# A decoder's residual stage after each context attention, pipelined over batches, and its mask product in quarters of the array

## What was changed

`residual_stage` takes the place of `after_stage`. It is written out for the four batches, without loops. TensorE transposes `attended` as it stands; the bias is a product of a row of ones with bo that opens each accumulation (four more fp32 matmuls of 1 row for each batch); two batches of projections have PSUM banks of their own; transposes and projections of later batches are placed between those of earlier ones. VectorE adds x, takes the statistics of four tiles together and works out 1/std and -mean/std; ScalarE then writes the normalised rows straight into x. GpSimd's bias additions and copies are gone.

In the masked attention each 128x128 mask product becomes two of 64x64 in different quarters of the array, so that the four products of two heads take all four quarters. For that a second copy of the transposed mask, with its halves exchanged, is loaded (two more DMAs) and converted on VectorE in the time layer.

```diff
@@ -724,8 +724,11 @@
                                             q4[half, 2 * g + pair], start=True, stop=masks is None)
                 if masks:
                     for j in range(2):
-                        last = nc.tensor.matmul(ps[:, 2 * pair + j], masks[2][:], masks[1][:, tc],
-                                                start=False, stop=True)
+                        for to in range(2):
+                            rows = (to + j) % 2 * HALF
+                            last = nc.tensor.matmul(ps[to * HALF:to * HALF + HALF, 2 * pair + j],
+                                                    masks[2][rows:rows + HALF, rows:rows + HALF],
+                                                    masks[1][rows:rows + HALF, j, tc], start=False, stop=True)
                 last.then_inc(scores_ready, 1)
 
...
-def after_stage(nc, name, x, x_t, ident, attended=None, blend=None, wo=None, bo=None,
...
-            if bo is not None:
-                pool.wait_ge(weights_loaded, 32)
-                for tt in range(TT):
-                    nc.gpsimd.tensor_tensor(x[:, tt], x[:, tt], bo_sb[:], op=ALU.add).then_inc(biased, 1)
...
-                    nc.gpsimd.tensor_copy(x[:, bass.ds(b * SC, SC)], fresh[:, par]).then_inc(kept, 1)
...
-                    if turns:
-                        act.wait_ge(att_turned, START + b)
-                        nc.scalar.activation(att[:, par], attended[:, bass.ds(b * SC, SC)], ACT.Copy)\
-                          .then_inc(att_copied, 1)
-                        act.wait_ge(att_turned, START + b + 1)
-                        act.wait_ge(projected, START + b * SC)
-                        nc.scalar.activation(att_t[:, par], ps[:, ATT:ATT + KC], ACT.Copy).then_inc(att_t_done, 1)
-                    norm.root(act, b)
-                    if out is None:
-                        act.wait_ge(x_turned, START + b + 1)
-                        act.wait_ge(stored[par], START + pair * 8)
-                        nc.scalar.activation(turned[:, par], ps[:, TURN:TURN + KC], ACT.Copy).then_inc(turned_done, 1)
...
+def residual_stage(nc, name, x, x_t, ident, attended, wo, bo):
+    TURN, OUT, KEEP = 0, 2, 6
+        wo_sb, bo_sb, ones, eps = sb("wo", [P, KC, D]), sb("bo", [1, D]), sb("ones", [1, P]), sb("eps", [P, 1])
+        att_t, y, turned = sb("att_t", [P, 2, KC, S]), sb("y", [P, 2, SC, D]), sb("turned", [P, 2, KC, S])
...
         @block.sync
         def _(sp):
+            sp.dma_start(wo_sb[:], wo.rearrange("(k p) f -> p k f", p=P)).then_inc(loaded, 16)
+            sp.dma_start(bo_sb[:], bo.rearrange("(a f) -> a f", a=1)).then_inc(loaded, 16)
             for b in range(B):
+                sp.wait_ge(x_kept, b + 1)
+                sp.dma_start(x_t[:, b * S:(b + 1) * S].rearrange("(k p) t -> p k t", p=P), turned[:, b % 2])\
+                  .then_inc(stored[b % 2], 16)
             for slot in range(2):
+                sp.wait_ge(stored[slot], 16 * (B // 2))
         @block.gpsimd
         def _(pool):
+            nc.gpsimd.memset(eps[:], LN_EPS).then_inc(ready, 1)
+            nc.gpsimd.memset(ones[:], 1.0).then_inc(ready, 1)
+        @block.tensor
+        def _(pe):
+            def turn_attended(b):
+                if b:
+                    pe.wait_ge(att_kept, b)
+                for sc in range(SC):
+                    for k in range(KC):
+                        last = nc.tensor.transpose(ps[:, TURN + k, sc * P:(sc + 1) * P],
+                                                   attended[:, b * SC + sc, k * P:(k + 1) * P], ident[:])
+                last.then_inc(att_turned, 1)
+            def way_out(b):
+                pe.wait_ge(att_kept, b + 1)
+                if b >= 2:
+                    pe.wait_ge(summed, (b - 1) * SC)
+                for sc in range(SC):
+                    to = ps[:, OUT + b % 2 * 2 + sc // 2, sc % 2 * D:(sc % 2 + 1) * D]
+                    nc.tensor.matmul(to, ones[:], bo_sb[:], start=True, stop=False)
+                    for k in range(KC):
+                        last = nc.tensor.matmul(to, att_t[:, b % 2, k, sc * P:(sc + 1) * P], wo_sb[:, k],
+                                                start=False, stop=(k == KC - 1))
+                    if sc % 2:
+                        last.then_inc(out_ready, 1)
+            def turn_normed(b):
+                if b:
+                    pe.wait_ge(x_kept, b)
+                for sc in range(SC):
+                    pe.wait_ge(normed, b * SC + sc + 1)
+                    for k in range(KC):
+                        last = nc.tensor.transpose(ps[:, KEEP + k, sc * P:(sc + 1) * P], x[:, b * SC + sc, k * P:(k + 1) * P],
+                                                   ident[:])
+                last.then_inc(x_turned, 1)
+            turn_attended(0)
+            pe.wait_ge(loaded, 32)
+            pe.wait_ge(ready, 2)
+            turn_attended(1)
+            way_out(0)
+            turn_attended(2)
+            way_out(1)
+            turn_normed(0)
+            turn_attended(3)
+            way_out(2)
+            turn_normed(1)
+            way_out(3)
+            turn_normed(2)
+            turn_normed(3)
         @block.scalar
         def _(act):
+            def keep_attended(b):
+                act.wait_ge(att_turned, b + 1)
+                if b >= 2:
+                    act.wait_ge(out_ready, 2 * (b - 1))
+                nc.scalar.activation(att_t[:, b % 2], ps[:, TURN:TURN + KC], ACT.Copy).then_inc(att_kept, 1)
+            def normalise(b):
+                part = slice(b * SC, (b + 1) * SC)
+                act.wait_ge(moments_done, (b + 1) * SC)
+                nc.scalar.activation(rstd[:, part], moments[:, part, 1], ACT.Sqrt, bias=eps[:, 0:1]).then_inc(root_done, 1)
+                act.wait_ge(scaled, 2 * b + 2)
+                for sc in range(SC):
+                    t = b * SC + sc
+                    nc.scalar.activation(x[:, t], y[:, b % 2, sc], ACT.Identity, scale=rstd[:, t:t + 1],
+                                         bias=offset[:, t:t + 1]).then_inc(normed, 1)
+            def keep_normed(b):
+                act.wait_ge(x_turned, b + 1)
+                if b >= 2:
+                    act.wait_ge(stored[b % 2], 16 * (b // 2))
+                nc.scalar.activation(turned[:, b % 2], ps[:, KEEP:KEEP + KC], ACT.Copy).then_inc(x_kept, 1)
+            keep_attended(0)
+            keep_attended(1)
+            act.wait_ge(ready, 2)
+            normalise(0)
+            keep_attended(2)
+            keep_normed(0)
+            normalise(1)
+            keep_attended(3)
+            keep_normed(1)
+            normalise(2)
+            keep_normed(2)
+            normalise(3)
+            keep_normed(3)
         @block.vector
         def _(dve):
+            for b in range(B):
+                part = slice(b * SC, (b + 1) * SC)
+                if b >= 2:
+                    dve.wait_ge(normed, (b - 1) * SC)
+                for sc in range(SC):
+                    t = b * SC + sc
+                    dve.wait_ge(out_ready, 2 * b + sc // 2 + 1)
+                    nc.vector.tensor_tensor(y[:, b % 2, sc], ps[:, OUT + b % 2 * 2 + sc // 2, sc % 2 * D:(sc % 2 + 1) * D],
+                                            x[:, t], op=ALU.add).then_inc(summed, 1)
+                for sc in range(SC):
+                    dve.wait_ge(summed, b * SC + sc + 1)
+                    nc.vector.bn_stats(stats[:, b * SC + sc], y[:, b % 2, sc]).then_inc(stats_done, 1)
+                for sc in range(SC):
+                    dve.wait_ge(stats_done, b * SC + sc + 1)
+                    nc.vector.bn_aggr(moments[:, b * SC + sc], stats[:, b * SC + sc]).then_inc(moments_done, 1)
+                dve.wait_ge(root_done, b + 1)
+                nc.vector.reciprocal(rstd[:, part], rstd[:, part]).then_inc(scaled, 1)
+                dve.wait_ge(scaled, 2 * b + 1)
+                dve.wait_ge(moments_done, (b + 1) * SC)
+                nc.vector.scalar_tensor_tensor(offset[:, part], moments[:, part, 0], -1.0, rstd[:, part],
+                                               op0=ALU.mult, op1=ALU.mult).then_inc(scaled, 1)
@@ -1322,7 +1260,7 @@
     with ExitStack() as ctx:
         sb = lambda n, shape, dt=FP32: ctx.enter_context(nc.sbuf_tensor(f"{name}_{n}", shape, dt))
         sem = lambda n: ctx.enter_context(nc.semaphore(f"{name}_{n}"))
-        rows, raw = sb("rows", [P, 2, SC, D]), sb("raw", [P, 2, SC, S], I32)
+        rows, raw = sb("rows", [P, 2, SC, D]), sb("raw", [P, 3, SC, S], I32)
         xs = sb("xs", [P, 2, KC, S + 1])
         mixed, before = sb("mixed", [P, 2, KC, S]), sb("before", [P, KC, S])
         w_sb, wo_sb, q_w_sb, q_b = sb("w", [P, 3, KC, D]), sb("wo", [P, KC, D]), sb("q_w", [P, KC, D]), sb("q_b", [P, 2])
@@ -1369,6 +1307,9 @@
             load_rows(1)
             for i, source in enumerate((mask, mask_t)):
                 sp.dma_start(raw[:, i], source.rearrange("(c p) t -> p c t", p=P)).then_inc(masks_loaded, 16)
+            for half in range(2):
```

(121 more changed lines are left out.)

## The computation

```python
scores = jnp.einsum('bhqd,bhkd->bhqk', q, k) * scale          # B 4, 16 heads of 16, 512 x 512
scores = jnp.where(mask == 0, -jnp.inf, scores)               # second layer only
attn = jax.nn.softmax(scores, axis=-1)
out = jnp.einsum('bhqk,bhkd->bhqd', attn, v)
out = out.transpose(0, 2, 1, 3).reshape(b, s, 256) @ Wo.T + bo
x = layernorm(x + out)                                        # (x - mean) / sqrt(var + 1e-5)
```

## The kernel as it stood

| what | value |
|---|---|
| median of 3 runs | 2092.06 us (2089.08 to 2092.69) |
| the profiled execution's own time | 2086.75 us |
| its span | 2084.7 us |
| TensorE, VectorE, ScalarE, GpSimd busy | 1537.4, 1170.9, 875.2, 295.9 us |
| granted TensorE clock, whole span | 0.863 |
| second context attention, 1230 to 1465 us: TensorE, VectorE, ScalarE busy | 227.34, 151.82, 135.85 us, clock 1.00 |
| residual stage of the first layer, 666 to 752 us: the same | 40.47, 23.31, 20.69 us, clock 0.65 |
| residual stage of the second layer, 1465 to 1556 us: the same | 40.69, 23.32, 23.17 us, clock 0.68 |
| masked maxima on VectorE (L822), idle before them | 81.7 us, 81.0 of it ended by TensorE's L711 |

### Its profile

How to read it: one execution, slowest core, us unless ns; L and a number is a source line. 1 busy time by engine, 2 the same in 40 slices (tenths; PEclk the granted TensorE clock), 3 DMA queues, 4 the chain that set the end, 5 groups by cost and what they waited for, 6 DMA issues and landing times. The chain is left out here.

```text
span 2084.7 us, 26302 instructions
## 1 busy us (share of the span) xinstructions
PE 1537.4 (74%) x8836; PEld 980.7 (47%) x8858; DVE 1170.9 (56%) x2242; ACT 875.2 (42%) x1096; POOL 295.9 (14%) x331
## 2 busy tenths in 40 slices
PE   7937888638887546999376279999532399999993
PEld 4622332313332325887132123333322399999993
DVE  3638885648883323111477367775122377777774
ACT  2204777205776211111433125556221366666661
POOL 0010000010001203443000100000203222222221
PEclk9967999857999667999688679999765599999997
DMA  7553330252330053775301322220024667777763
GB/s 242 213 176 57 65 75 17 81 122 47 72 67 9 21 204 93 187 178 123 111 13 48 93 44 58 51 47 17 18 73 135 188 193 216 209 213 211 216 197 91
DMA packets 197102, 233.96 MB, mean 112 GB/s; under 512 B 27152, under 2 KB 143760, under 8 KB 197008
## 3 DMA queue, kind: packets, MB, share of 16 engines
q1 hardware_dynamic: 180640, 212.04, 35.5%
q0 software_dynamic: 14304, 18.65, 5.4%
q10 hardware_dynamic: 2064, 2.10, 0.3%
HBM read 168.32 MB, written 64.01 MB: 111 GB/s over the span
## 5 line engine op out<-in xcount | busy, mean ns | idle before, releaser
L1965 PE MATMUL mx_ps<-mx_x_hi,mx_up_hi 128*128 128x256 f32 x736 | 206.9, 281 | 12.7 <-DVE mx_x_lo L2064 12.7
L822 DVE CUSTOM_DVE_ANT_0 x1a_masked<-x1a_ps,mask_q 128x512 f32<-128x512 f32 x256 | 166.5, 688 | 81.7 <-PE x1a_ps L711 81.0
L1965 PE MATMUL mx_ps<-mx_x_hi,mx_up_lo 128*128 128x256 f32 x736 | 206.7, 281 | 0.0
L1965 PE MATMUL mx_ps<-mx_x_lo,mx_up_hi 128*128 128x256 f32 x736 | 206.7, 281 | 0.0
L825 DVE TENSOR_REDUCE x0a_shift<-x0a_ps 128x1 fp32r<-128x512 f32 x256 | 164.7, 685 | 35.5 <-PE x0a_ps L711 26.8
L825 DVE TENSOR_REDUCE l0a_shift<-l0a_ps 128x1 fp32r<-128x512 f32 x256 | 164.7, 685 | 33.5 <-PE l0a_ps L711 24.7
L795 ACT ACTIVATE x1a_probs<-x1a_ps 128x1024 f32<-128x1024 f32 x128 | 124.4, 1022 | 121.9 <-PE x1a_ps L727 121.9
L795 ACT ACTIVATE l0a_probs<-l0a_ps 128x1024 f32<-128x1024 f32 x128 | 123.9, 1022 | 96.6 <-PE l0a_ps L723 94.0
L795 ACT ACTIVATE x0a_probs<-x0a_ps 128x1024 f32<-128x1024 f32 x128 | 123.8, 1022 | 72.5 <-PE x0a_ps L723 69.8
L1965 PEld LDWEIGHTS mx_ps<-mx_x_hi,mx_up_hi 128*128 128x128 f32 x736 | 139.7, 190 | 13.1 <-issue 13.1
L2056 DVE TENSOR_TENSOR mx_up_lo<-mx_staged,mx_up_hi 128x1024 fp32r<-128x1024 f32 x92 | 112.0, 1218 | 52.0 <-ACT mx_up_hi L2007 51.1
(11 more groups left out here) (342 smaller groups left out, 2961.0 us busy)
## 6 DMA issues: line engine op xcount, KB each, us to landing
mx_staged<-in_L_ffn_gate_up_w SPq DMA_DIRECT2D x184, 256.0 KB, 4.1
mx_staged<-in_L_ffn_down_w SPq DMA_DIRECT2D x46, 512.0 KB, 5.9
ee_up<-in_L_ffn_w SPq DMA_DIRECT2D x32, 512.0 KB, 4.9
x_k<-pr_x_hi SPq DMA_DIRECT2D x32, 256.0 KB
ee_down<-in_L_ffn_w SPq DMA_DIRECT2D x16, 512.0 KB, 3.8
l0a_q<-q_parts SPq DMA_DIRECT2D x32, 192.0 KB, 4.7
l0a_k<-l_k SPq DMA_DIRECT2D x32, 192.0 KB, 5.2
x0a_q<-q_parts SPq DMA_DIRECT2D x32, 192.0 KB, 4.7
```

Of the source, the lines that this page charges most:

```text
L822: nc.vector.tensor_tensor_reduce(masked[:, j], ps[:, bank], masks[0][:, sc], 1.0, LEAST, ALU.add, ALU.max, largest[:, m:m + 1]).then_inc(m ...
L1965: last = nc.tensor.matmul(ps[:, 2 * (pair % 2) + which, f * SLOTS:(f + 1) * SLOTS], w[:, par, pair, k, which, cols], x[:, par, k], start=( ...
```

## On the chip

Change in run time: -3.0%.

The changed kernel took 2025.46 us (median of 4 runs, 2021.44 to 2032.71) against 2091.32 before (4 runs): a ratio of 0.9699, 95% interval 0.9679 to 0.972. It is faster, by 66 us; the prediction was 76 us less (2016 us, range 1990 to 2045).

What follows compares the result with a forecast made beforehand. Stages follow one another, with TensorE pacing the pipelined residual stages and VectorE then limiting the masked attention's steps more. Sum: 2092 - 27 (masks) - 54 (residual stages) + 5 (time layer) = 2016 us, range 1990 to 2045.

Steps and rivals of the forecast that it cites:

- Residual stages: Both residual stages: batches pipelined at TensorE's pace, 46 to 59 us each, 21 to 34 less; 27 taken, twice, 54 off.
- half as much again for the bias products: Residual stages, each batch: a projection of 5.70 us plus half that for bias products, within about 10.7 us a batch.
- the 1.10 us for transposes: Residual stages, each batch: two groups of transposes at 1.10 us, within about 10.7 us a batch, 43 for four.
- some 30 us if its clock stays high in the denser work: Residual stages: four batches at TensorE's pace take some 30 us instead of 43 if its clock stays high.
- Masks: Masked attention: quarters overlap, a pair's mask products fall from 0.54 to about 0.3 us; about 27 us off in all.
- Time layer: Time layer: half as many mask bytes again and one more conversion add about 5 us; VectorE already waits 4.2 us.
- The contrary case: Masked attention: quarters run one behind another, costing 55 us; with weaker residual gains, 2105 us in all; slower 0.03.

## Looking back

### Why the prediction was right in its outcome, and which of its terms were off

**The main cause.** The kernel went from 2091.32 to 2025.46 us mainly since its two residual stages now work on several batches at a time: TensorE has the next batch's product ready while other engines normalise the last one. Of the 65.0 us between the two profiled executions, 46.6 come from these two stages (80.0 to 60.9 us and 79.8 to 52.3) and 20.9 from the masked attention; 8.2 are given back in the time layer, and stages that the change doesn't touch were 5.7 us shorter. What the overlap is worth was measured with a bias product of 128 rows, which keeps the granted clock high: one batch after the other the first stage took 67.0 us, overlapped 42.2, so 24.8 us, of which some 9, as an estimate, come since the overlapped stage spent less of its work at the lower clock. The bias product of one row that the change uses then gives 18.7 us back (60.9). The step from 80.0 to 67.0 us was not taken apart by runs: it holds the copy of `attended`, the bias and the copy back taken off the chain, the bias products put on it, and some 4 us of clock by the same estimate. The second stage's lengths are 79.8, 66.0, 42.5 and 52.3 us.

**Residual stages, forecast 46 to 59 us each, 27 us less.** The mechanism was right: TensorE sets the pace of the overlapped stage; it worked without a gap from 674 to 720 us of a stage that ended at 730.9. With the batches put one after the other and nothing else changed, the kernel was back at 2081.71 us and the stages at 89 us, at a lower clock than before the change; with the clock largely restored by 128 rows the stages were still 24.8 and 23.5 us longer than overlapped. The size was off, by 8 us in the first stage, which took 60.9 us and so missed its range. The term that was off is the way out (the products with Wo and the bias), 5.70 us "and half as much again for the bias products", 8.6 us a batch, which counted columns alone: it measured 12.5 us at the lower clock (675.11 to 687.59) and 6.8 at the higher. The 5.70 us were read from a way out that began at 0.50 and ended at 1.00, and the 1.10 us for transposes at 1.00, where they take 1.9 us at 0.50. Products of one row cost two things more. First, each is followed and preceded by a gap in loading weights: a tile's way out takes 1.69 us at full clock against 1.30 with a bias product of 128 rows, and 3.15 against 2.56 at 0.50, 7 to 8 us a stage. Second, with one-row products in the stream the granted clock stayed at 0.50 (1.2 GHz) for 30 us of gapless work from the first way out on in the first stage and for 14 us in the second, where the same stream with 128 rows had 1.00 after 1.2 and 2.9 us. The forecast's lower bound, "some 30 us if its clock stays high in the denser work", needed a clock that the changed kernel had only late. The Trainium skill's page "TensorE: Matmul & The Clock Gate", section "What's actually happening", says that the clock is held back by default and that activity releases it. The trace agrees for the stream of 128-row products; in the stream with one-row products, windows with TensorE busy for 4.00 of 4.00 us had 0.50 up to the late rise. With 128 rows throughout, the kernel took 1992.38 us. The moment of the rise goes with the length: six stages with overlapped batches and one-row products were profiled, in three kernels, and took 52.2 to 53.2 us where the clock rose 14 us after the first way out began, 59.5 and 60.9 where it rose after 29 and 30; the two with 128 rows took 42.2 and 42.5. It probably spreads the kernel's time too, whose runs lie 11 us apart, against 3 us with 128 rows.

**Masks, forecast 27 us.** The reason was right: four quarters run side by side. The products of a pair hold TensorE for 0.35 us instead of 0.54, and a step went from 3.74 to 3.36 us, which is 0.38 x 64 = 24 us. With the same small products placed in two quarters only, they held TensorE for 0.55 us, and the stage took 290.4 us, longer than the 286.7 before the change. The Trainium skill's page "TensorEngine Tiling (Array Packing)", section "Available Configurations", lists a configuration of four 64x64 tiles, and the trace agrees: four products in four quarters end 0.41 us after the first began. Some 3 us of the difference between 24 and the measured 20.9 lie in the first steps: the granted clock was still 0.50 in the first two, and the third way into the values began 10.4 us after the first, where it had been 8.3 us before the change.

**Time layer, forecast 5 us more, measured 8.2.** In three other kernels with the same time layer, their changes being in the residual stages alone, it was 5.5 to 6.0, so the forecast was off by 1 to 3 us. VectorE waits for all mask loads in front of the mixing of batch 0, which needs no mask. Before the change that wait of 4.2 us cost next to nothing, since the mixing then still waited 0.32 us for its input from ScalarE; with a third megabyte the wait became 11.3 us (9.5 to 9.9 in the three others), and nearly all of the additional time went through to the stage: stage less wait is 178.3 us before and 178.5 to 179.4 in the four. With the wait moved behind the mixing and the next statistics, and the same bytes loaded, the stage went from 190.7 (188.0 to 188.5 in the others) to 184.2 us. The forecast put 5 us on bytes and a conversion and never asked what else stands ready behind the wait.

**The sum.** 2016 us was forecast and 2025 measured, inside the range, but with every term on the dear side: the residual stages gave 7 us less, the masks 6 us less, and the time layer cost 3 us more. Against that, luck rather than forecast, untouched stages were 6 us shorter. They sum up to 1449.2 to 1451.7 us in all six kernels with the new residual stages, against 1455.7 in the one profile before; why is open. The contrary case, quarters that run one behind another, did not occur.

### What to carry to other kernels

When a stage is a chain of four engines for each batch, put the batches' parts in each engine's program so that TensorE always has the next batch's product ready; here, with bias products of 128 rows, that took a stage from 67.0 to 42.2 us, and about 16 of these 24.8 us are left without the clock's part. Cost a product with one or few rows by more than its columns: read the gaps in the weight loads around it and the granted clock of the stretch, and if the identity is at hand try it with all rows. And a wait should stand directly in front of the first instruction that needs it, since a load that grows later turns a harmless early wait into the stage's path.

### What the runs showed of the hardware that was not expected

TensorE's granted clock stayed at 0.50 for a long time in a stream without gaps in which one-row fp32 products were a third of the instructions of each way out: in six profiled stages it rose 13.6 to 13.7 us after the first way out began in four, and after 29.0 and 30.4 in two, each time in transposes and never in a way out. With the batches one after the other it rose once in each stage, ahead of the last way out, and fell back to 0.50 within that way out, in which TensorE was busy for 4.00 of 4.00 us; the mean over those stages of 89 us was 0.53 and 0.52. With 128 rows in the same places and the batches overlapped it was 1.00 from 1.2 and 2.9 us after the first way out began, and rose within that way out. Why this is so is not shown here; the runs show that replacing the row of ones by the 128-row identity, with the columns and the number of products kept, moved the clock. With the shorter gaps below that is 28.5 us in the two profiled executions' residual stages (60.9 and 52.3 us against 42.2 and 42.5), and 33 between the two kernels' medians, which come from different sets.

Changing between one-row and 128-row products costs 0.39 us for a tile of six instructions at full clock (1.69 against 1.30 us) and 0.59 at 0.50 (3.15 against 2.56), seen as 0.33 us at full clock in which no weights are loaded, ahead of the bias product and again behind it. The Trainium skill's page "TensorEngine Tiling (Array Packing)", section "Key Properties", says that changing the tiling mode drains TensorE. Whether a one-row product counts as such a change is not shown by any run here.
